# Turning the first eight tiles on TensorE in a mixture-of-experts bias layer

## The edit

The first eight tiles are turned by TensorE transposes (`turn_first`), in two batches of four. VectorE and ScalarE each copy half of a turned tile into the last eight slots of x, whose own loads come later. `make_first_zp` multiplies a batch with the router on all 128 rows, two 64-column halves of the array, with no second half of z to add. Groups become nine units: two of four tiles, seven of eight. The entry matrices are made on 32x64 tiles of the array, 32 tiles of x at a time. The spread router `rT4` is filled by 16 DMAs between buffers on the chip instead of TensorE. The softmax of the second batch comes before most of the second group's turning on VectorE, and the eight output tiles of group 0 come before group 1's zp is done.

```diff
-OS = 8
-GS = C // OS
+OS = 4
+GS = C // (OS * NQ)
-EARLY = 2 * GT
+EARLY = NJ // 2
+HG = GT // 2
+UNITS = [(0, HG), (HG, HG)] + [(GT * g, GT) for g in range(1, NG)]
...
+            sp.wait_ge(rT_kept, 1)
+            for b in range(NQ):
+                for q in range(NQ):
+                    sp.dma_start(rT4[Q * q:Q * q + Q, b].rearrange("p c e -> p (c e)"),
+                                 rT_sb[Q * b:Q * b + Q].rearrange("p c e -> p (c e)")).then_inc(rT4_loaded, 16)
+            for j in range(2 * GT, SLOTS - GT):
+                load_x(j)
+            for b in range(2):
+                sp.wait_ge(zp_done, b + 1)
+                for j in range(SLOTS - GT + HG * b, SLOTS - GT + HG * (b + 1)):
+                    load_x(j)
...
+            begin(0)
+            softmax(0)
+            turn_pair(1, 0, 1)
+            begin(1)
+            softmax(1)
+            for pair in range(2, GT // 2):
+                turn_pair(1, 0, pair)
+            for pair in range(1, GT // 2):
+                turn_pair(1, 1, pair)
+            turn(2, 0)
+            turn(2, 1)
...
+            def turn_first(j):
+                pe.wait_ge(x_loaded[j], 16)
+                if j == 1:
+                    pe.wait_ge(rT_kept, 1)
+                for half in range(2):
+                    if 2 * j + half >= 3:
+                        pe.wait_ge(first_kept[1 - half], j - 1 + half)
+                    for c in range(HC // 2):
+                        at = P * (HC // 2 * half + c)
+                        last = nc.tensor.transpose(first_bank(j, half)[:, P * c:P * c + P], x_sb[:, j, at:at + P], ident[:])
+                    last.then_inc(first_done, 1)
+
+            def make_first_zp(b):
+                for half in range(2):
+                    pe.wait_ge(first_kept[half], HG * (b + 1))
+                for c in range(HC):
+                    for s in range(2):
+                        last = nc.tensor.matmul(first_zp_ps[b][NE * s:NE * s + NE, :], rT_sb[:, c, :],
+                                                first_xT[b][:, c, PAIR * s:PAIR * (s + 1), :].rearrange("p t n -> p (t n)"),
+                                                start=(c == 0), stop=(c == HC - 1))
+                last.then_inc(zp_done, 1)
...
+            def make_mats(tiles, done):
+                for f in range(GS):
+                    for q in range(NQ):
+                        for p in range(PAIR):
+                            at = BANK * (q % 2) + P * f
+                            last = nc.tensor.matmul(out_ps[q // 2][C * p:C * p + C, at:at + P],
+                                                    w_rows[Q * q:Q * q + Q, f, :], att_diag[Q * q:Q * q + Q, p, :, tiles],
+                                                    start=True, stop=True, tile_position=(Q * q, C * p))
+                last.then_inc(done, 1)
...
+            make_mats(slice(0, EARLY), early_done)
+            turn_first(3)
+            turn_first(4)
+            pe.wait_ge(small_kept, 1)
+            make_first_zp(0)
+            turn_first(5)
+            pe.wait_ge(early_kept, 2 * HH)
+            make_first_z(0)
+            turn_first(6)
             make_logits(0)
+            turn_first(7)
+            pe.wait_ge(logits_kept, 1)
+            make_mats(slice(EARLY, NJ), late_done)
+            make_first_zp(1)
+            pe.wait_ge(late_kept, HH)
+            make_first_sT(0)
+            make_first_z(1)
+            make_logits(1)
+            pe.wait_ge(experts_loaded, 16)
+            out_pair(0, 0)
+            out_turn(0, 2, 0)
+            out_turn(0, 3, 0)
+            make_first_sT(1)
+            out_turn(0, 2, 1)
+            out_turn(0, 3, 1)
+            out_pair(0, 2)
+            pe.wait_ge(sT_kept, 2)
+            make_half(1, 0)
+            out_pair(0, 3)
+            make_half(1, 1)
+            make_z(1)
+            make_logits(2)
+            make_half(2, 0)
+            make_half(2, 1)
+            pe.wait_ge(out_kept, GT)
+            make_sT(1)
+            make_z(2)
+            out_pair(1, 0)
+            make_logits(3)
+            out_pair(1, 1)
```

More of the change, by code:

```diff
@@ L159, in sT_bank, with scores_of, unit_of, first_bank @@
         def sT_bank(g):
-            return out_ps[1][:, 0:GT * P] if g == 0 else p_high if g == NG - 1 else sT_ps
+            return out_ps[1][:] if g == 1 else p_high if g == NG - 1 else sT_ps
+        def scores_of(u):
+            return scores[:, HG:GT] if u == 1 else scores[:, 0:UNITS[u][1]]
+        def unit_of(j):
+            return j // HG if j < GT else j // GT + 1
+        def first_bank(j, half):
+            at = BANK * ((2 * j + half + 1) % 3)
+            return p_ps[:, at:at + BANK]
+        def first_half(j, half):
+            chunks = slice(HC // 2 * half, HC // 2 * (half + 1))
+            return first_xT[j // HG][:, chunks, j % HG, :], first_bank(j, half).rearrange("p (c n) -> p c n", n=P)
         block = ctx.enter_context(nc.Block())
@@ L171, in _ @@
             sp.dma_start(router_sb, router).then_inc(router_loaded, 16)
[L172 to L177, removed]
-                load_x(j)
-            for p in range(PAIR):
-                sp.dma_start(experts_sb[C * p:C * p + C, :], expert_bias).then_inc(experts_loaded, 16)
-            for j in range(2 * GT, SLOTS):
-                load_x(j)
+            for j in range(PAIR):
+                load_x(j)
+            for q in range(NQ):
+                sp.dma_start(w_rows[Q * q:Q * q + Q].rearrange("p f i -> p (f i)"),
+                             w_koi.rearrange("k (s q f) i -> q (k s) (f i)", s=OS, q=NQ)[q]).then_inc(mats_loaded, 16)
+            sp.dma_start(bias_rows, bias_k.unsqueeze(1).to_broadcast([K, OS, C])).then_inc(mats_loaded, 16)
+            for j in range(PAIR, GT + HG):
+                load_x(j)
+            sp.dma_start(experts_sb[:], expert_bias.unsqueeze(0).to_broadcast([PAIR, NE, H])).then_inc(experts_loaded, 16)
+            for j in range(GT + HG, 2 * GT):
+                load_x(j)
[9 more added lines that the diff above has]
+                for j in range(SLOTS - GT + HG * b, SLOTS - GT + HG * (b + 1)):
+                    load_x(j)
             for j in range(NJ):
@@ L206, in _ @@
             pool.memset(ones[:], 1.0).then_inc(consts_set, 1)
[L207 to L214, removed]
@@ new lines, in _ @@
+            for u, (start, n) in enumerate(UNITS):
+                if u >= 1:
+                    pool.wait_ge(logits_kept, u)
+                pool.tensor_tensor(logit_bias[:, 0:n], ab_all[:, start:start + n].unsqueeze(2).to_broadcast([P, n, NE]),
+                                   r_sum.unsqueeze(1).to_broadcast([P, n, NE]), ALU.mult).then_inc(logit_bias_scaled, 1)
+                pool.wait_ge(logit_bias_scaled, u + 1)
+                pool.tensor_tensor(logit_bias[:, 0:n], logit_bias[:, 0:n], rb_all.unsqueeze(1).to_broadcast([P, n, NE]),
@@ L224, in _, with keep_first @@
                                    ALU.add).then_inc(logit_bias_ready, 1)
-                pool.wait_ge(z_halves_kept, g + 1)
-                pool.tensor_tensor(z_sb, z_sb, z_halves[:, :, 1, :], ALU.add).then_inc(z_kept, 1)
+                if start >= GT:
+                    pool.wait_ge(z_halves_kept, start // GT)
+                    pool.tensor_tensor(z_sb, z_sb, z_halves[:, :, 1, :], ALU.add).then_inc(z_kept, 1)
         @block.scalar
         def _(act):
-            def keep_zp(g):
[L231 to L235, removed]
+            def keep_first(j):
+                act.wait_ge(first_done, 2 * j + 2)
+                into, bank = first_half(j, 1)
+                nc.scalar.activation(into, bank, ACT.Copy).then_inc(first_kept[1], 1)
@@ L268, in keep_pair, with keep_mats @@
                 keep_out(FIRST[g] + 2 * pair + 1)
[L270 to L280, removed]
+            def keep_mats(tiles, first, h, done, kept):
+                act.wait_ge(done, 1)
+                nc.scalar.activation(aT_all[:, tiles, :].rearrange("p j (s f) -> p f s j", s=OS)[:, 2 * GS * h:2 * GS * (h + 1)],
+                                     out_ps[h][:].rearrange("p (f s j) -> p f s j", s=OS, j=EARLY)[:, :, :, tiles.start - first:tiles.stop - first],
+                                     ACT.Copy).then_inc(kept, 1)
             act.dma_start(w2_sb[:], w2).then_inc(net_loaded[2], 16)
@@ L295, in _ @@
             act.wait_ge(rT_done, 1)
-            nc.scalar.activation(rT_sb, p_ps[:, 0:BANK].rearrange("p (c e) -> p c e", c=HC), ACT.Copy).then_inc(rT_kept, 1)
+            nc.scalar.activation(rT_sb, rT_ps.rearrange("p (c e) -> p c e", c=HC), ACT.Copy).then_inc(rT_kept, 1)
             act.wait_ge(net_dve, 3)
             nc.scalar.activation(att_exp[:], att_shifted[:], ACT.Exp).then_inc(net_act, 1)
[L299 to L304, removed]
@@ L313, in _ @@
[L313 to L319, removed]
-            exponentials(0)
[L321 to L326, removed]
+            for j in range(3):
+                keep_first(j)
@@ new lines, in _ @@
+            for h in range(HH):
```

(173 more changed lines are left out.)

173 lines of the change are left out of this document (75 added, 98 removed).

## What the kernel has to compute

```python
h = gelu(cond @ W0 + b0); h = gelu(h @ W1 + b1)          # 128 x 128
att = softmax(h @ W2 + b2)                               # 128 x 8
agg_w = einsum('bk,koi->boi', att, weight)               # 128 x 64 x 64
flat = einsum('boi,bih->boh', agg_w, x) + (att @ bias_k)[:, :, None]   # x: 128 x 64 x 1024
scores = softmax(flat @ router_weight.T + router_bias)   # 8192 x 64
topk_w, topk_idx = top_k(scores, 8)
w_dense = zeros.at[rows, topk_idx].add(topk_w)
return x + flat * topk_w.sum(-1) + w_dense @ expert_bias
```

## Where the time went without the edit

| | |
|---|---|
| time, median of 3 (lowest to highest) | 238.25 us (234.76 to 239.45) |
| profiled execution, time | 236.05 us |
| profiled execution, span | 234.2 us |
| TensorE matmuls busy | 218.1 us, 93% |
| VectorE busy | 151.3 us, 65% |
| ScalarE busy | 116.0 us, 50% |
| moved by DMA | 68.92 MB, 294 GB/s over the span |
| granted TensorE clock | 0.998 of full speed |

### Its profile

The page is one execution under the profiler, slowest core; times in us unless marked ns, Lnnn a source line. Parts: engine busy times, 40 slices in busy tenths (PEclk is TensorE's granted clock), DMA queues, the critical chain, the costliest instruction groups (busy, mean ns, idle before and its releaser), DMA issues.

```text
span 234.2 us, 8045 instructions
## 1 busy us (share of the span) xinstructions
PE 218.1 (93%) x3524; PEld 118.8 (51%) x3524; DVE 151.3 (65%) x431; ACT 116.0 (50%) x127; POOL 33.7 (14%) x34
## 2 busy tenths in 40 slices
PE   3999769789999999999989999999999999999991
PEld 2656537654565466546535546546554745434330
DVE  3594588998973987288936895489629850680002
ACT  3457053044357344654327524743564417667662
POOL 2023024024000420024002400041002402000000
PEclk9999999999999999999999999999999999999999
DMA  6999999307997999898996999799976314475877
GB/s 127 366 416 410 340 364 409 129 3 247 359 340 283 353 394 326 308 336 319 344 348 227 369 383 363 283 346 367 372 288 240 150 62 179 183 318 224 332 288 279
DMA packets 20779, 68.92 MB, mean 294 GB/s; under 512 B 3526, under 2 KB 3912, under 8 KB 20744
## 3 DMA queue, kind: packets, MB, share of 16 engines
q1 hardware_dynamic: 20448, 68.33, 78.8%
q10 hardware_dynamic: 296, 0.07, 0.2%
HBM read 34.84 MB, written 33.55 MB: 292 GB/s over the span
## 4 chain that ended last, share of the span: by engine, by line
PE 83%; DMA 5%; ACT 3%; DVE 3%; issue 2%; SPq 1%; ACTq 1%; POOL 1%; DVEq 0%
PE out_ps L533 35%; PE p_ps L483 24%; PE p_ps L533 5%; DMA x_sb<-in_x_dram 3%; PE p_ps L508 3%; PE p_ps L493 3%; PE p_ps L550 3%; PE p_ps L499 3%; PE out_ps L535 2%; DVE xT_sb L363 2%; PE out_ps L561 2%; DMA scores<-in_L_cond_b_dram 1%; ACT zp_sb L236 1%; ACT out_sb L263 1%; PE out_ps L593 1%
## 5 line engine op out<-in xcount | busy, mean ns | idle before, releaser
L539 PE MATMUL out_ps<-x_sb,aT_own 64*64 64x512 f32 x228 | 105.6, 595 | 0.0
L533 PE MATMUL out_ps<-x_sb,aT_own 64*64 64x512 f32 x228 | 105.4, 594 | 0.0
L363 DVE STREAM_TRANSPOSE xT_sb<-x_sb 128x1024 f32<-128x1024 f32 x64 | 74.5, 1216 | 37.3 <-DMA x_sb<-in_x_dram 32.0
L535 PE MATMUL out_ps<-experts_sb,sT_sb 64*64 64x512 f32 x192 | 88.9, 597 | 0.0
L537 PE MATMUL out_ps<-experts_sb,sT_sb 64*64 64x512 f32 x192 | 88.9, 597 | 0.0
L263 ACT ACTIVATE out_sb<-out_ps,out_bias,w_sum 128x1024 f32<-128x1024 f32 (+1 forms) x57 | 65.8, 1191 | 40.9 <-PE out_ps L539 37.6
L483 PE MATMUL p_ps<-xT_sb,rT 32*64 32x256 f32 x2048 | 60.4, 377 | 3.8 <-issue 3.5
L483 PEld LDWEIGHTS p_ps<-xT_sb,rT 32*64 32x64 f32 x2048 | 47.1, 131 | 21.3 <-issue 15.7
L533 PEld LDWEIGHTS out_ps<-x_sb,aT_own 64*64 64x64 f32 x228 | 27.8, 133 | 55.0 <-issue 41.3
L226 POOL TENSOR_TENSOR z_halves<-z_halves 128x512 f32<-128x512 f32 x8 | 10.2, 1275 | 122.3 <-ACT z_halves L244 122.3
L539 PEld LDWEIGHTS out_ps<-x_sb,aT_own 64*64 64x64 f32 x228 | 27.7, 133 | 0.0
(11 more groups left out here) (101 smaller groups left out, 247.1 us busy)
## 6 DMA issues: line engine op xcount, KB each, us to landing
x_sb<-in_x_dram SPq DMA_DIRECT2D x64, 512.0 KB, 6.8
out_dram<-out_sb SPq DMA_DIRECT2D x62, 512.0 KB, 4.3
out_dram<-out_sb SPq DMA_DIRECT2D x4, 256.0 KB, 2.8
experts_sb<-n_L_ffn_expert_bias_dram SPq DMA_DIRECT2D x2, 256.0 KB, 16.6
out_sb<-L_ffn_router_weight_dram SPq DMA_DIRECT2D x1, 256.0 KB, 4.2
out_sb<-in_L_cond_weight_dram SPq DMA_DIRECT2D x2, 128.0 KB
out_sb<-in_cond_dram SPq DMA_DIRECT2D x1, 64.0 KB, 1.8
out_sb<-in_L_cond_W_dram SPq DMA_DIRECT2D x1, 64.0 KB
```

Source lines behind the costliest of these rows:

```text
L363: last = nc.vector.transpose(xT_sb[:, half, :, t:t + 2, :].rearrange("p c t r -> p t c r"), x_sb[:, j % SLOTS:j % SLOTS + 2, H // 2 * half ...
L533: nc.tensor.matmul(into[low, to_a], aT_own[low, own, :], x_sb[low, s, to_a], start=first, stop=last)
L535: nc.tensor.matmul(into[low, to_b], sT[high, own_high, low], experts_sb[high, to_b], start=first, stop=last)
L539: done = nc.tensor.matmul(into[high, to_b], aT_own[high, own, :], x_sb[high, s, to_b], start=first, stop=last)
```

## Forecast, written ahead of the run

TensorE was taken to bound the kernel, its work coming out about even, so its pauses decide: 238.25 + 2.2 for group 1's later output - 1 for earlier x loads = 239.5 us, range 234.0 to 245.0.

## On the chip

New time over old: 1.059, so slower.

The changed kernel took 251.2 us, median of 4 (249.7 to 254.0), against 237.6 for the kernel before, median of 4: the ratio is 1.059, 95% interval 1.045 to 1.074. It is 13.6 us slower.

What follows compares the result with a forecast made beforehand.

Steps and rivals of the forecast that it cites:

- The opening: Group 0 from 9.4 us: 24 to 25 us of work, some 2.5 of pauses; first output at about 36.5 us, not 49.5.
- its way to a slower end at 245 us: Every turning holds TensorE up in the opening, first output at 42 us; slower by over 2% had chance 0.22.
- Loads and stores: Only DMA term in the sum: earlier x loads may give a microsecond back later, counted as minus 1 us.
- Pauses at a full clock: TensorE pauses counted in us alone, some 2.5 us in the opening; no term for a slower clock.
- The bare chain of the second group: After group 1's zp, 14.3 us plus 2.2, only 12 us of work fill it; output at about 76 us, 2 later.

## Review

### Why the prediction was wrong

The prediction said 239.5 us and no measurable change; the kernel took 251.2, a ratio of 1.059. The main cause is one line of the change that the prediction did not look at. The expert biases, two loads of 64 partitions before, became one load whose outermost dimension is the repetition of 2. In the changed kernel's trace that load takes 23.6 us, from 12.4 to 36.0, and of the x tile behind it 14 of 16 parts land by 25.5 us and two only at 37. With this load put back alone the changed kernel took 243.4 us: about 8 of the 13.6 us (7.8 by the medians, 8.5 by the ratios to the kernel before).

The Trainium skill, page "DMA: Bandwidth & Descriptors", section "Rules for kernel authors", says that an outermost dimension of size c below 16, such as a leading repetition with zero stride, confines the whole transfer to at most c engines. The trace agrees: two parts of 16 are late.

Point by point:

- **The opening: right in kind, and closer than it should have been.** It said that the first output would begin at 36.5 us in place of 49.5. It began at 36.0, but only because of a wait of 2.5 us for the experts that the sum did not have; with the experts in two loads it began at 33.0. So the opening was 3 us shorter than summed, and the agreement of 36.0 with 36.5 is luck. The rows of the kernel before priced the work well: a turning of eight blocks took 1.05 us against 1.09, the half-array zp 3.67 against 3.8. The fear that every turning would hold TensorE up, its way to a slower end at 245 us, did not come about; the end was slower for other reasons.
- **Loads and stores: the step that failed.** The sum had one term for DMA, "earlier x loads may give a microsecond back", and put every wait for a load or a store at nothing. Nothing in it asked whether the experts, first needed at 49.5 us before and at 33 now, or the first store would find a free path. They did not. Before, the 26 x tiles that fit had landed at 44.9 us and DMA stood idle (a busy share of 0.01 from 48 to 54), so the first store, issued at 53.6, found it empty and landed at 56.3. Now the first store was issued at 44.2 us behind x tiles that were still on their way, landed at 58.5, and the fifth output tile waited for its buffer, which stopped TensorE for 4.2 us. With the experts in two loads the store still took 14.8 us. When six x tiles were put behind the first stores besides (three behind the second, three behind the fourth), it landed at 45.3 and the kernel took 237.9 us: another 4 to 5.5 us.
- **Pauses at a full clock: mis-sized.** The sum took pauses at their length. But from 34.7 to 41.5 us, 58.6 to 65.4 and 75.6 to 82.5 the granted clock was at half, 1.2 of 2.4 GHz, each time during or just after TensorE had stood: 2.5 us for the experts, 4.2 for a buffer, and 1.2 and 2.5 in the second group's chain (a third pause there, of 1.0, came when the clock was down). In these stretches sets of output matmuls started every 0.85 us and not 0.43, six such sets in each of the first two, and group 2's zp took 10.0 us and not 7.2. That is 6 x 0.42 twice and 2.8, about 7.8 us. The first two stretches came with the waits for the experts and for the buffer, and neither is left in the kernel with two expert loads and six x tiles behind the stores. There, four useless matmuls in the chain's gaps kept the clock full and brought 237.9 down to 236.4 us.
- **The bare chain of the second group: about right, with luck in the sum.** It said that group 1's output would begin at about 76 us instead of 74.0, 39.5 us behind the first output. With loads and stores put in order it began at 76.5, but there the opening ended 3.5 us earlier than forecast and 2.8 us of half clock stood in the chain, and these two errors nearly cancel. Without the half clock the stretch is about 40.7 us long, 1 us over the forecast. In the changed kernel itself group 1's output began at 89.0. The 13 us beyond the forecast are, to a few tenths, 2.5 for the experts, 5.4 for buffers (4.2, 0.6 and 0.5) and 7.8 of half clock, less 3 for an opening that would have ended at 33.5.
- **A rival that fell only in part.** The 16 small loads of the spread router hold the load queue from 21 to 36 us. With them moved behind x tile 21 and the single expert load left in, tile 16 landed at 46.2 us against 45.9, so there they were not what held x back. The total of that run (255.7 us) settles nothing, since the spread router, late itself, stopped the third output tile. With the experts in two loads, x tile 16 landed 5.4 us behind tile 15 and not the usual 1.3, while the small loads landed; what they add there to the store's wait is not measured.

### What to carry to other kernels

When a change makes work begin earlier, ask of every load and store around it what it found when it began late: a store that met an empty queue at 53 us meets 14 us of loads at 44. Read the outermost dimension of each changed transfer in the diff, however small: one that repeats a tensor twice brought the last two of 16 parts of the x tile behind it 11 us after the other 14. Here pauses of TensorE of 2.5, 4.2 and 4.6 us (the last in three parts) came with 2.5, 2.5 and 2.8 us of loss by half clock, so price both.

### What was not expected of the hardware

- One load of 512 KB by a leading repetition of 2 took 23.6 us, and two loads of 256 KB issued at the same point took 12.6 and 14.9 us among the same x traffic. In the kernel before the change, with a first output at 49 us, the single load cost 2 to 3 us (ratio 1.012, 1.005 to 1.018); in the changed kernel about 8.
- In the kernel with the experts in two loads, pauses of 1.2 and 2.5 us with 1.1 us of work between them were followed by half clock from 67.2 to 74.0 us, with a third pause of 1.0 us in it. With four idle matmuls among them the clock stayed full and the following zp took 7.16 us and not 9.1. The kernel before had a pause of 1.8 us and shorter ones in the same chain, with other matrices' work between them, and kept its clock.
